# GRU and ternary FFN on eight cores: eight x products ahead of the steps, keep_new by constants, arctanh by Newton steps

**Trace summary.** How to read it: one execution, slowest core, us unless ns; L and a number is a source line. 1 busy time by engine, 2 the same in 40 slices (tenths; PEclk the granted TensorE clock), 3 DMA queues, 4 the chain that set the end, 5 groups by cost and what they waited for, 6 DMA issues and landing times.

```text
span 314.6 us, 6660 instructions; the slowest of 8 cores (302.1 to 314.6 us)
## 1 busy us (share of the span) xinstructions
PE 213.6 (68%) x2546; PEld 89.1 (28%) x2546; DVE 204.9 (65%) x579; ACT 137.2 (44%) x325; POOL 102.4 (33%) x210
## 2 busy tenths in 40 slices
PE   2139399998999866667668665554544655797592
PEld 0013133343444333323223222221211212243241
DVE  0207956777446587776667888766658696668971
ACT  1001131343423255565553555656475636276840
POOL 1201202333212233334444445433413362356400
PEclk9999758888888888888886889999995787589988
DMA  5999971000000024430000444320000000000001
GB/s 99 310 344 345 333 191 77 2 2 0 4 2 2 0 85 147 166 120 25 0 4 2 126 128 147 97 109 0 2 0 1 2 2 0 2 0 0 0 11 64
DMA packets 6580, 23.23 MB, mean 74 GB/s; under 512 B 512, under 2 KB 904, under 8 KB 5392
## 3 DMA queue, kind: packets, MB, share of 16 engines
q1 hardware_dynamic: 6544, 22.76, 22.8%
HBM read 22.24 MB, written 0.52 MB: 72 GB/s over the span
## 4 chain that ended last, share of the span: by engine, by line
PE 37%; DVE 33%; ACT 14%; DMA 5%; issue 4%; POOL 3%; SPq 1%; DVEq 1%; ACTq 0%; POOLq 0%
PE bank L482 14%; PE bank L460 14%; ACT opened L657 6%; DMA stage<-w_ih 5%; DVE inner L812 5%; DVE keep_new L819 5%; DVE inner L815 4%; DVE share_new L824 4%; DVE change_hi L843 4%; DVE change_flat L839 4%; PE bank L475 3%; PE bank L547 3%; DVE rowm L1108 2%; ACT raw L754 2%; ACT inner L659 1%
## 5 line engine op out<-in xcount | busy, mean ns | idle before, releaser
L482 PE MATMUL bank<-whh_hi,change_hi 128*32 128x384 f16 x848 | 51.8, 372 | 62.1 <-DVE change_hi L843 62.1
L460 PE MATMUL bank<-stage 128*32 128x384 f32 x512 | 57.2, 588 | 11.0 <-DMA stage<-w_ih 11.0
L327 POOL TENSOR_TENSOR share_old<-opened,hcur 128x128 f32<-128x128 f32 x52 | 26.1, 502 | 101.9 <-ACT opened L657 101.9
L657 ACT ACTIVATE opened<-bank,sc 128x256 f32<-128x256 f32 x53 | 25.1, 473 | 74.0 <-PE bank L482 74.0
L475 PE MATMUL bank<-gates,by_c 128*32 128x384 f32 x424 | 52.2, 574 | 0.0
L482 PEld LDWEIGHTS bank<-whh_hi,change_hi 128*32 128x32 f16 x848 | 20.6, 104 | 101.4 <-DVE change_hi L843 88.0
L342 POOL TENSOR_TENSOR hcur<-share_new,share_old 128x128 f32<-128x128 f32 x56 | 30.2, 539 | 47.6 <-DVE share_new L824 47.6
L812 DVE SCALAR_TENSOR_TENSOR inner<-bank,sc,opened 128x128 f32<-128x128 f32 x53 | 18.5, 350 | 31.1 <-ACT opened L657 30.8
L659 ACT ACTIVATE inner<-inner 128x128 f32<-128x128 f32 x56 | 17.3, 309 | 46.8 <-DVE inner L815 46.8
L754 ACT ACTIVATE raw<-raw,at 128x512 f32<-128x512 f32 x48 | 31.6, 706 | 0.0
L482 PE MATMUL bank<-whh_lo,change_hi 128*32 128x384 f16 x512 | 30.5, 366 | 1.2 <-DVE whh_lo L886 1.2
(11 more groups left out here) (145 smaller groups left out, 243.6 us busy)
## 6 DMA issues: line engine op xcount, KB each, us to landing
raw<-w SPq DMA_DIRECT2D x12, 1024.0 KB, 6.2
stage<-w_ih SPq DMA_DIRECT2D x4, 768.0 KB, 13.0
stage<-w_hh SPq DMA_DIRECT2D x3, 768.0 KB, 18.5
stage<-x_t SPq DMA_DIRECT2D x1, 1024.0 KB, 8.2
gains<-g SPq DMA_DIRECT2D x1, 1024.0 KB, 27.5
stage<-w_hh SPq DMA_DIRECT2D x2, 384.0 KB, 20.2
gains<-g SPq DMA_DIRECT2D x2, 256.0 KB, 27.3
stage<-x_res SPq DMA_DIRECT2D x1, 512.0 KB, 7.3
```

Of the source, the lines that this page charges most:

```text
L460: last = pe.matmul(x_bank[i % 2][tile(j), P:], xT[:, k, tile(place(i))], wih[:, k, j, :], start=(k == 0), stop=(k == KC - 1), skip_group_c ...
L482: last = pe.matmul(sum_bank[t % RING][tile(j), 0:G3], state[:, tile(k)], w[:, k, j, :], start=False, stop=False, skip_group_check=True)
L657: act.activation(opened[:, :], sums[:, P:G3], ACT.Sigmoid, scale=scale).then_inc(opened_done, 1)
```

**Old kernel.**

| what | value |
|---|---|
| median of 3 runs | 317.29 us (317.27 to 317.54) |
| the profiled execution's own time | 316.48 us |
| span of the profiled core | 314.6 us (cores: 302.1 to 314.6) |
| busy: PE / DVE / ACT / POOL | 213.6 (68%) / 204.9 (65%) / 137.2 (44%) / 102.4 (33%) us |
| first x product starts; W_hh products of step 3 start | 21.18; 46.8 us |
| reductions of W_hh (L1108) | 1.7 us for 128x1536, between the blind steps |
| PE between 34.5 and 39.5 us | idle |
| a step with an x product, 49 to 66 us | 4.7 us |
| sigmoids of steps 11, 12, 13, 14 and 15 start | 89.24, 94.75, 100.26, 106.82, 110.72 us |
| `keep_new` at 119 us; at 230 us | 0.34; 0.58 us |
| W_hh product (L482 x16) at 231.7 us; at 238.9 us | 0.83; 1.47 us |
| ScalarE table loads at 230.5, 232.0 and 234.8 us | 1.28 us each |

**Computes.**

```
# x [4, 512, 512] -> GRU over 512 tokens -> FFN with ternary weights -> + x
def cell(h, x):
    gi = x @ W_ih + b_ih ; gh = h @ W_hh + b_hh       # 512 -> 1536 each
    r = sigmoid(i_r + h_r) ; z = sigmoid(i_z + h_z)
    n = tanh(i_n + r * h_n)
    return (1.0 - z) * n + z * h
def _ternary_quant(w):
    s = mean(|w|)
    return round(tanh(w / (s + EPS))) * arctanh(s)
def _linear_bit(x, w, g):                             # act_quant: 127 levels of the row's largest
    return act_quant(rmsnorm(x, g)) @ ternary_quant(w).T
h = silu(_linear_bit(y, w1, g1)) * _linear_bit(y, w2, g2)
out = x + _linear_bit(h, w3, g3)                      # w1, w2: 2048 x 512, w3: 512 x 2048
```

**Modification.**

- The x products are fed as W_ih's blocks arrive: for each block k, the matmuls of products 0 to 4 (in five different banks), and products 5, 6 and 7 follow in banks that are free so early. Eight are thus made before step 3, and the other eight one in each of steps 3 to 10, whole and ahead in the same two halves.
- The small inputs are loaded through ScalarE's queue; SyncE's begins with x and W_ih.
- The scale of W_hh is made from the largest row sum of absolute values, which ScalarE adds up (five pieces, 1536 or 768 wide, between the blind steps), where VectorE took the largest absolute value. VectorE now scales 2.5 of the four blocks of W_hh, ScalarE 1.5, VectorE ahead of `by_c`.
- `keep_new` is `1 - update` by two constants; H_SCALE moves into `share_new`, now a scalar_tensor_tensor.
- arctanh of the three means is no longer made by Ln and one Newton step on ScalarE and VectorE: GpSimd makes a first value after step 46, and three steps of Newton (six small operations on GpSimd, one Tanh on ScalarE each) follow in steps 47 to 49.
- A one-element Silu stands behind the last step, ahead of the last rows' copy.

```diff
-    AHEAD = 5
+    AHEAD = 8
+    TOGETHER = 5
...
+        def x_home(i):
+            first = (x_bank[0], x_bank[1], h_bank[0], h_bank[1], sum_bank[2], sum_bank[0], sum_bank[1])
+            return first[i] if i < len(first) else x_bank[i % 2]
...
-            sp.dma_start(h0[:, :], h0_t).then_inc(small_in, 16)
...
+            act.dma_start(h0[:, :], h0_t).then_inc(small_in, 16)
...
+            def first_root():
+                pool.wait_ge(mean_sb, 3)
+                chain(pool.tensor_tensor(at[:, 5, :], at[:, 0, :], at[:, 0, :], ALU.mult))
+                chain(pool.tensor_scalar(at[:, 6, :], at[:, 5, :], -9.0, 15.0, ALU.mult, ALU.add))
+                chain(pool.tensor_tensor(at[:, 7, :], at[:, 6, :], kconst[:, 7:8].broadcast_to([P, 3]), ALU.pow))
+                chain(pool.tensor_scalar(at[:, 8, :], at[:, 5, :], -4.0, 15.0, ALU.mult, ALU.add))
+                chain(pool.tensor_tensor(at[:, 9, :], at[:, 8, :], at[:, 0, :], ALU.mult))
+                pool.tensor_tensor(at[:, 3, :], at[:, 9, :], at[:, 7, :], ALU.mult).then_inc(root_done, 1)
+            def next_root(n):
+                pool.wait_ge(root_tanh, n)
+                chain(pool.tensor_tensor(at[:, 5, :], at[:, 4, :], at[:, 4, :], ALU.mult))
+                chain(pool.tensor_scalar(at[:, 6, :], at[:, 5, :], -1.0, 1.0, ALU.mult, ALU.add))
+                chain(pool.tensor_tensor(at[:, 7, :], at[:, 6, :], kconst[:, 7:8].broadcast_to([P, 3]), ALU.pow))
+                chain(pool.tensor_tensor(at[:, 8, :], at[:, 0, :], at[:, 4, :], ALU.subtract))
+                chain(pool.tensor_tensor(at[:, 9, :], at[:, 8, :], at[:, 7, :], ALU.mult))
+                pool.wait_ge(root_done, n)
+                pool.tensor_tensor(at[:, 11 if n == NEWTON else 3, :], at[:, 3, :], at[:, 9, :], ALU.add)\
+                    .then_inc(root_done, 1)
...
+                if t == LOG:
+                    first_root()
+                if LOG < t <= LOG + NEWTON:
+                    next_root(t - LOG)
...
-            for i in range(AHEAD):
-                if i == 0:
-                    for k in range(KC):
-                        pe.wait_ge(wih_in[k], 16)
-                if i == AHEAD - 1:
-                    pe.wait_ge(hscale_sb, 1)
-                    to_row(rowm[:, KC:KC + 1], P + 1, max_done, 2)
-                x_matmuls(i, None)
+            for k in range(KC):
+                pe.wait_ge(wih_in[k], 16)
+                for i in range(TOGETHER):
+                    for j in range(KC):
+                        last = x_matmul(i, k, j)
+                    if k == KC - 1:
+                        last.then_inc(x_ps, 1)
...
+            x_matmuls(TOGETHER, None)
+            x_matmuls(TOGETHER + 1, 0)
+            to_row(rowm[:, KC:KC + 1], max_done, 2)
+            x_matmuls(TOGETHER + 1, 1)
+            everywhere(P + 1, 2)
+            for i in range(TOGETHER + 2, AHEAD):
                 x_matmuls(i, None)
...
+            def total_weight(n):
+                k, j = min(n, KC - 1), slice(0, KC) if n < KC - 1 else slice(KC // 2 * (n - KC + 1), KC // 2 * (n - KC + 2))
+                act.wait_ge(whh_in[n], 16)
+                act.activation(whh_hi[:, k, j, :], whh_raw[:, k, j, :], ACT.Abs,
+                               accum_out=rowm[:, n:n + 1] if n < KC else rowm[:, KC + 2:KC + 3]).then_inc(total_done, 1)
             for t in range(MAIN):
+                if t == 0:
+                    total_weight(0)
+                    total_weight(1)
+                if t == 1:
+                    total_weight(2)
+                if t == 2:
+                    total_weight(3)
+                    total_weight(4)
...
-                if t == LOG:
-                    act.wait_ge(ratio_done, 1)
-                    act.activation(at[:, 4, :], at[:, 3, :], ACT.Ln).then_inc(ln_done, 1)
-                    act.wait_ge(ln_done, 1)
-                    act.activation(at[:, 5, :], at[:, 4, :], ACT.Tanh, scale=0.5).then_inc(ln_done, 1)
+                if LOG < t <= LOG + NEWTON:
+                    act.wait_ge(root_done, t - LOG)
+                    act.activation(at[:, 4, :], at[:, 3, :], ACT.Tanh).then_inc(root_tanh, 1)
...
+            act.activation(scr[:, 0, 0:1], kconst[:, 0:1], ACT.Silu).then_inc(table_set, 1)
+            act.wait_ge(table_set, 2)
             keep_rows(MAIN - 1, STEPS - 1, main_count)
...
-                dve.tensor_scalar(keep_new[:, :], update, NEG_H, H_SCALE, ALU.mult, ALU.add).then_inc(keep_done, 1)
+                dve.tensor_scalar(keep_new[:, :], update, -1.0, 1.0, ALU.mult, ALU.add).then_inc(keep_done, 1)
...
-                dve.tensor_tensor(share_new[:, t % 2, :], inner[:, :], keep_new[:, :], ALU.mult).then_inc(new_done, 1)
+                dve.scalar_tensor_tensor(out=share_new[:, t % 2, :], in0=inner[:, :], scalar=H_SCALE, in1=keep_new[:, :],
+                                         op0=ALU.mult, op1=ALU.mult).then_inc(new_done, 1)
...
-            def largest_weight(n):
-
-                k, j = min(n, KC - 1), slice(0, KC) if n < KC - 1 else slice(KC // 2 * (n - KC + 1), KC // 2 * (n - KC + 2))
-                dve.wait_ge(whh_in[n], 16)
-                return dve.tensor_reduce(rowm[:, n:n + 1] if n < KC else rowm[:, KC + 2:KC + 3], whh_raw[:, k, j, :],
-                                         AX.XY, ALU.max, apply_absolute_value=True)
```

More of the change, by code:

```diff
@@ L120, in gru_ffn_program @@
         carry_h = sb("carry_h", [P, P], F32)
-        kconst = sb("kconst", [P, 7], F32)
+        kconst = sb("kconst", [P, 8], F32)
         sc = sb("sc", [P, 16], F32)
@@ L127, in gru_ffn_program @@
         W_SCALE, H_SCALE, C, INV_C, INV_H = (sc[:, i:i + 1] for i in range(5))
-        NEG_H, H_MAX = sc[:, 6:7], sc[:, 7:8]
+        H_MAX = sc[:, 7:8]
         raw = sb("raw", [P, RAW], F32)
@@ L188, in gru_ffn_program @@
                              "dve_chain", "bias_sb", "hn_sb", "x_ps", "x_sb"))
[L189 to L192, removed]
+        bias_ps, max_ps, one_done, total_done = (sem(n) for n in ("bias_ps", "max_ps", "one_done", "total_done"))
+        abs_chain, abs_done, sum_done, mean_sb, root_chain, root_done, root_tanh, wtanh_done, wq_done = (
+            sem(n) for n in ("abs_chain", "abs_done", "sum_done", "mean_sb", "root_chain", "root_done", "root_tanh",
+                             "wtanh_done", "wq_done"))
         STEP_NAMES = ("sums_ps", "turned_ps", "opened_done", "cand_done", "inner_a", "inner_done",
@@ L244, in gru_ffn_program, with x_before, x_ready @@
         X_MATMULS = KC * KC
+        def x_home(i):
+            first = (x_bank[0], x_bank[1], h_bank[0], h_bank[1], sum_bank[2], sum_bank[0], sum_bank[1])
+            return first[i] if i < len(first) else x_bank[i % 2]
+        def x_before(i):
+            return i - 1 if i > TOGETHER + 3 else (i % 2 + 1 if i > TOGETHER + 1 else 0)
         def x_part(t, late_part):
             if (t, late_part) in X_JOBS:
-                return AHEAD + X_JOBS.index((t, late_part)) // 2
-            return None
+                n = X_JOBS.index((t, late_part))
+                return AHEAD + n // 2, n % 2
+            return None
+        def x_ready(t):
+            return [AHEAD + n // 2 for n in range(1, len(X_JOBS), 2) if X_JOBS[n][0] == t]
         READY = (5, 21, 37)
@@ L255, in gru_ffn_program @@
         LOG = MEAN[-1] + 1
+        NEWTON = 3
         def pieces(starts_at, t):
@@ L313, in _ @@
         def _(pool):
-            for i, value in enumerate((1.0 / D, 1.0 / H, EPS, -0.5, 0.0, ROUND, 1.0)):
+            for i, value in enumerate((1.0 / D, 1.0 / H, EPS, -0.5, 0.0, ROUND, 1.0, -1.0)):
                 last = pool.memset(kconst[:, i:i + 1], value)
@@ L353, in keep_base, with chain @@
                         .then_inc(base_kept, 1)
+            chained = [0]
+            def chain(ins):
+                chained[0] += 1
+                ins.then_inc(root_chain, 1)
+                pool.wait_ge(root_chain, chained[0])
+            def first_root():
[16 more added lines that the diff above has]
+                    .then_inc(root_done, 1)
             def inv_rms(S, j, width, src, dst):
@@ L435, in _, with to_row @@
         def _(pe):
-            pe.wait_ge(const_done, 2)
-            def to_row(of, col, made, n):
+            def to_row(of, made, n):
                 pe.wait_ge(made, n)
@@ L442, in to_row, with everywhere @@
                     .then_inc(max_ps, 1)
+            def everywhere(col, n):
                 pe.wait_ge(one_done, n)
@@ L450, in add_up, with x_matmul @@
                                  skip_group_check=True)
+            def x_matmul(i, k, j):
+                return pe.matmul(x_home(i)[tile(j), P:], xT[:, k, tile(place(i))], wih[:, k, j, :], start=(k == 0),
+                                 stop=(k == KC - 1), skip_group_check=True)
             def x_matmuls(i, part):
                 if part != 1:
-                    at_least(pe, x_sb, i - 1)
+                    at_least(pe, x_sb, x_before(i))
                 half = X_MATMULS // 2
```

(85 more changed lines are left out.)

11 lines of the change are left out of this document (3 added, 8 removed).

**Forecast.** No engine bounds the whole: TensorE and W_hh's preparation up to step 13, later each step's loop through four engines. Terms 5 + 5.8 + 3.3 + 2 - 1 + 1 + 0.5 = 16.6 us, 16 kept: 301.3 us, range 296.5 to 306.5.

**Outcome.** Change in run time: -7.6%.

The kernel takes 292.80 us (median of 8 runs, 291.93 to 293.35) beside 317.14 us before (8 runs, 315.86 to 317.54): a ratio of 0.9238 (95% interval 0.9221 to 0.9256), 24.3 us less. The forecast was 301.3 us with a range of 296.5 to 306.5.

What follows compares the result with a forecast made beforehand.

Steps and rivals of the forecast that it cites:

- As faster steps may meet a lower clock: Whole kernel: faster steps may meet weight loads or a lower clock, so 16 us of the summed 16.6 us were kept.
- The start: Ahead of step 3: block-fed products, ScalarE row sums and x products 5 to 7 start step 3 some 5 us earlier.
- Three steps without x product: Steps 11 to 13 lose their x product: 3 x 1.77 = 5.3 us, plus perhaps half a microsecond in step 13.
- The table loads: Step 46 and after: Ln's loads go, 3.3 us; faster W_hh products, 2 us; GpSimd's Newton chains cost 1 us.
- Silu's table: Early Silu table behind the last step: saves up to one table load, 1 us.
- keep_new: Constants for keep_new in the steps save little, as share_new gets dearer: 0.5 us.
- The second pass over the states: Strongest way to slower, with costly Newton chains and ScalarE sums: whole GRU repeated, well over 500 us; chance 3 in 100.

**Why the prediction was right in direction and 8.5 us too high.**

The forecast was 16 us less (301.3 us, range 296.5 to 306.5); measured were 24.3 us less (292.8 us). **The main cause of the miss is TensorE's granted clock.** The kernel before was measured at 317.14 us while six of eight cores of its profile ran at a granted 0.81 from about 30 to 190 us; the same kernel takes 305.5 us where they keep 1.00. The kernel after kept 1.00 from 50 to 190 us in its profile (one core showed less for 10 us), and measured beside the kernel before at 305.46 us it takes 293.42. So 12.0 us are what the change takes out at the full clock, and the other 12 us are the clock's. Whether the change had a hand in the clock's return is open, as said below. The profile before showed the size of it: cores 0 and 1, at 1.00, ended at 302.1 and 303.7 us, the others at 312.3 to 314.6. On one pair of rows, 50 to 80 us, TensorE issued 428 matmul instructions at 1.00 and 364 at 0.81.

0.81 is neither of the clock's two levels but 0.81 of the upper one, 2.4 GHz. The lower one, 1.2 GHz, shows as 0.50: core 3 before had it from 40 to 44 us, behind a TensorE idle from 34.5 to 39.5 us. The Trainium skill, "TensorE: Matmul & The Clock Gate", section "Seeing it yourself", describes such a third state, 13/16 of the clock, as a peak-current limit that takes a whole die once three of its cores run dense matmuls. This case's 0.81 fits the number, and four cores of die 1 had it together; but on die 0 two cores stayed at 1.00 beside two at 0.81, so the whole die did not fall. And the kernel after ran all eight cores through x products, TensorE busy for nearly all of the time from 12.5 to 35 us, at 1.00. On both points the measurement decides here.

Point by point:

- **"As faster steps may meet a lower clock."** This is the step that failed. The forecast started from 317.3 us, read every length on core 3 at its 0.81, took that clock as given in both kernels, and let it move only to the worse. The runs showed the opposite: the full clock came back, for some 12 us. That this could happen was to be read from cores 0 and 1, which had 1.00 before; that it would happen, no row told. In one execution of the kernel after, two cores did show the low clock (0.857 and 0.833), and it took 301.34 us, which is the forecast's 301.3. One execution without a trace is a hint that the sum was about right at the clock it was priced at, and no proof.
- **The start, forecast 5 us.** It gave 5 us to three things together: products fed from the first block of W_ih, row sums on ScalarE in place of VectorE's reductions, and x products in TensorE's idle stretch. Right mechanism, a little small: step 3's sigmoid came 6.3 us earlier on the slowest core (47.85 to 41.58), 6.6 on core 0. The three do not add. Starting on W_ih's blocks alone, in the kernel before, brought nothing (306.96 us beside 305.54), because TensorE then waited 11 us for the reductions of W_hh. Putting the reductions back into the new kernel cost 6.3 us (299.61 us beside 293.35, both without their long executions), and starting the x products only behind all of W_ih and the small inputs about 4 (297.54 us). Either wait is long enough to hide most of the other.
- **Three steps without x product, forecast 5.8 us.** Steps 11 to 13 did fall to 3.65 us. At 0.81 they had been 17.6 us together, so 6.6 us fell away, but at 1.00 they had been 14.7 (83.03 to 97.74 us), so the change's own part is 14.71 - 10.95 = 3.8 us. The rest belongs to the clock: the forecast's 5.8 us, read at 0.81, is the size for a core at 0.81. With only five products early, the kernel took 299.10 us: 5.7 us more than with eight, as TensorE was also idle in place of products 5 to 7 and came to step 3 at the low clock.
- **The table loads, forecast 3.3 + 2 - 1 = 4.3 us.** It gave 3.3 us to the loads, 2 us to a better clock behind them, and took 1 us off for GpSimd's chains. Measured with Ln put back: 2.6 us; steps 46 to 55 on core 0: 2.3 us. The 3.3 us are about right (step 46 fell from 7.2 to 3.65 us on core 0). The other two terms came to a loss of 1.5 us and not to a gain of 1 us: on core 0 steps 47 to 50 took 17.3 us, where they took 15.8 us before and with Ln put back. The low clock there is not the loads' doing alone: core 0 before had 0.50 from 214 us on, ahead of its first load at 218.84 us, and the slowest core after had 0.50 from 204 to 212 us with no load at all. How much of steps 47 to 49 (4.48, 4.55 and 4.36 us on core 0) is GpSimd's chains and how much is this clock, no run separates.
- **Silu's table, forecast 1 us.** The load moved, nothing came of it: from step 55 to the end took 42.37 us before and 42.49 after on core 0. On the slowest cores the first Silu of the FFN came 1.1 us sooner after the last step's sigmoid (7.33 to 6.26 us), then it waited for TensorE.
- **keep_new, forecast 0.5 us.** Near the measured gain, but by luck. `keep_new`'s mean fell from 0.47 to 0.24 us, and `share_new` rose from 0.295 to 0.362. In the steps near 155 us `keep_new` left the chain of core 0, but a ScalarE operation of 0.32 us beside it took its place, and a step fell only from 3.69 to 3.65 us. From step 14 to step 46 core 0 gained 0.85 us, of which 0.67 lie in step 45 (4.32 to 3.65 us), where the kernel before met the low clock (a product of 1.50 us at 215.78 us). No run took the constants back alone.

Summed on core 0 by stretch: 6.6 + 3.6 + 0.85 + 2.3 - 0.1 = 13.3 us (the two kernels measured beside each other at the full clock give 12.0). The forecast's terms were 16.6 us, so they were 3 to 5 us too rich for the full clock, and the missing clock term of 12 us more than made up for it. The second pass over the states, to which the forecast gave 3 in 100 and a time well over 500 us, did not come.

What stays open is why the clock was low in all 8 runs of the kernel before and in none of the 8 after when the change was measured. Beside the experiments, on three chips, the kernel before was near 317 us or above in 3 of 13, 0 of 9 and 1 of 9 runs. The new kernel and its four variants had a long execution in 4 of 25: 301.34 us in one of 6 with the whole change, 304.45 in one of 5 with Ln, 308.12 and 309.76 in two of 5 with the reductions, none in 4 with the late start and none in 5 with five early products. The kernel before with its x products fed by block had none in 10. No trace of them was kept, but the clocks of their cores are on record: each had two neighbouring cores of one die at a mean of 0.83 to 0.86, and these were the longest. So the low clock comes with the new kernel too, about as often there (4 in 25) as with the old one (4 in 31). It does not come each time with the late start (no core at 0.81 in the one profile of it), nor with the reductions (1.00 from 50 to 180 us with them restored). But in the first measurement it was 8 in 8 against 0 in 8, and no variant was run there. Whether the change makes it rarer could not be settled.

**What to carry to other kernels.**

Look at the granted clock of every core before pricing anything: lengths of TensorE's steps read on a core at 0.81 hold a term that can vanish, as these 12 us did, and a core at 1.00 in the same profile prices the change without it (13.3 us here, where 12.0 were measured at the full clock). Where several waits end close to each other ahead of a join (weights landed, weights reduced, products made), removing one alone may be worth nothing, and undoing one of three may cost more than its share; price the join, not the piece. A chain of tiny operations moved to an idle engine is only free if it is shorter than the slack in each step: here a chain of 2.5 us on GpSimd held `share_old`, GpSimd's next operation of the step, back.

**What the runs showed of the hardware that was not expected.**

- The low grant can differ within a die: cores 0 and 1 at 1.00 beside cores 2 and 3 at 0.81, for more than 100 us. It cost 11.4 us in steps 3 to 46 (core 3's 181.1 us against core 0's 169.6), 8.9 us of it in steps 3 to 13, where TensorE bound the steps. In four long executions of the new kernel and its variants it was again two cores of a die, at mean clocks of 0.83 to 0.86.
- `keep_new` with two operands read per partition took 0.59 us beside GpSimd's subtraction and 0.34 to 0.35 us away from it; with two constants it took 0.22 us beside the same subtraction and 0.21 away from it. Beside GpSimd's product of `share_old` it took 0.48 us even so (215.44 us on core 0). Two rows of core 0's timelines, first before, then after. POOL's row is the subtraction:

```profile
158.03 0.59 DVE L819 TENSOR_SCALAR keep_new<-opened,sc 128x128 f32<-128x128 f32 x1
158.08 0.45 POOL L335 TENSOR_TENSOR room_a<-share_old,base 128x128 f32<-128x128 f32 x1
```

```profile
155.45 0.22 DVE L907 TENSOR_SCALAR keep_new<-opened 128x128 f32<-128x128 f32 x1
155.50 0.48 POOL L348 TENSOR_TENSOR room_a<-share_old,base 128x128 f32<-128x128 f32 x1
```

- A power of three elements per partition on GpSimd took 0.91 to 1.16 us, where its other operations of that size took 0.19 to 0.35.
- A table load took 1.28 us, and the operation after it began at once (209.07 to 210.37 us). The Trainium skill, "ScalarE: Activation LUTs", section "What ACT_TABLE_LOAD costs", gives 1.283 us, which agrees, and a drain of 1.38 us on top, which no row here shows.
